# Moving the next batch's capped attention from the expert layer to the two uncapped attentions before it

## The chip, the cores and the metric

The kernel runs on one core of one Trainium2 chip. The time is the device time of one execution in microseconds; lower is better. TensorE (PE in the profile) multiplies matrices, with its weight loads shown apart as PEld; VectorE is DVE, ScalarE is ACT, GpSimd is POOL, and SyncE (SP) issues the transfers. Each engine takes its own instructions strictly in the order of the program and waits on semaphores for the others.

## The reference, cut to what matters

Four batches of 1024 tokens of 256 numbers pass eight layers, each closed by adding the layer's input and normalising:

```python
x = _layernorm(x + _L0_attn_ref(x, ...))   # capped: 16 heads of 16, 4 key heads, rotary, rms norms
x = _layernorm(x + _L0_ffn_ref(x, ...))    # ternary weights, gelu
x = _layernorm(x + _L1_attn_ref(x, ...))   # convolution and scan
x = _layernorm(x + _L1_ffn_ref(x, ...))    # silu gate
x = _layernorm(x + _L2_attn_ref(x, ...))   # retention
x = _layernorm(x + _L2_ffn_ref(x, ...))    # uncapped: 16 heads of 16, 16 key heads
x = _layernorm(x + _L3_attn_ref(x, ...))   # uncapped: 8 heads of 32, one key head, rotary, rms norms
x = _layernorm(x + _L3_ffn_ref(x, ...))    # shared expert and 8 experts, top 2
```

The capped attention takes `softmax(50 * tanh(scores / 50)) @ v` under a causal mask, the uncapped ones `softmax(scores) @ v`. The capped scores need no maximum; the uncapped ones are first reduced to a row maximum, which is subtracted.

## The kernel before

Tokens lie in 8 tiles of 128, so a head has 36 causal blocks of 128 by 128. All stages of a batch follow each other with a barrier of all engines between two blocks of code (the exit of a block or a `Core`). The batches 0 to 2 are one loop (`nc.Fori(0, B - 1)`); the last batch is written out after it (`more` is false there).

The first batch's capped attention runs alone (`Front`, named `first`). Then each batch runs: the closing of the capped attention (`close_layer` c0), the ternary layer (c1), the scan (c2), the gated layer (c3), the retention (c4), and what this text calls the rear: the projection p2, the 16-head attention a2, its closing c5, the projection p3, its norms and rotation r3, the 8-head attention a3, and its closing c6. Each of these is alone on the chip. After the rear the batches 0 to 2 run `Experts` (h3) beside the next batch's `Front` (`next`: projection, norms, 16 capped heads), and the last batch runs `Experts` alone.

Two programs run beside each other by `weave`: each is a generator that yields a planned time before every piece of an engine's work, and `blend` writes out the piece with the lowest time next. The order on each engine is thus fixed when the kernel is built; `stamps` stretches one program's planned times.

In the uncapped `attention` (a2, a3) a head passes five score tiles of up to eight blocks (`Sp`, two tiles of 1024 columns in PSUM) and, two heads ahead, twelve maxima tiles of up to four blocks (`S1`, two tiles of 512). ScalarE exponentiates a score tile (L703), VectorE reduces a maxima tile (L759) and at the head's end splits the maxima in three bf16 parts (L767 to L774). TensorE turns those parts (L585) and ScalarE copies them under the queries (L708). Queries and keys are cast by ScalarE (L710), split in bf16 parts by GpSimd (L447 to L456), turned by TensorE through the bank `TP` (L516) and copied back by VectorE (L746). `weigh` (L612) multiplies with the values, VectorE takes the sums (L788), TensorE turns them (L622) and VectorE divides (L795, L797). Heads run in a loop, four to a pass.

The capped attention (`CappedAttention`) has five score tiles of 1024 columns a head, two in PSUM; ScalarE takes tanh (L1303) and then exp (L1310) of each. Its turnings and its turned sums share one bank.

The experts' weights pass a ring of two buffers. The first two parts are loaded beside p3 (`fill=ring`), as is the next batch's transposed input. With `shared=True` (beside `Front`) the experts' sums share the two banks of the gate and up products; alone they have two of their own.

Of the kernel before, what the change touches and what calls it, by code (L numbers as in the profile page):

```python
# [27 lines left out]
P = 128  # L28
# [836 lines left out]

class Project:
# [165 lines left out]
class CappedAttention:  # L1032


    D, NH, K0, ROWS, GW, NG, NSL, NPB, LAG = 16, 16, 256, 96, 32, 4, 2, 4, 2

    def __init__(self, nc, c, core, name, norm, QK, V, SVT, Y, consts, banks, when):
# [4 lines left out]
        self.SEG = segments(SEG0, self.NG, self.place)  # L1042
# [8 lines left out]
        self.Pb = [sb(f"P{i}", [P, SEG0 * P]) for i in range(self.NPB)]  # L1051
        self.Sp = [x[:, 0:SEG0 * P] for x in banks[0:2]]
        self.TP = banks[2][:, :].bitcast(BF16)
        self.TO = banks[2][:, 0:self.NSL * P]
        self.O = banks[3]
# [25 lines left out]
    def vector(self, dve):  # L1081
# [53 lines left out]
        for n in range(NH + 1):  # L1135
# [13 lines left out]
            if n:  # L1149
                yield self.seg(n, 4)  # L1150
                divide(n - 1)
# [45 lines left out]
    def tensor(self, pe):  # L1197
        nc, NS, NH = self.nc, self.NS, self.NH

        def turn(x, i):  # L1200
            if x[0] == "q":
                pe.wait_ge(self.q_stacked, x[1] + 1)
                if x[1] >= 3:
                    pe.wait_ge(self.y_done, x[1] - 2)
            else:
                pe.wait_ge(self.k_stacked, x[1] + 1)
                if x[1]:
                    pe.wait_ge(self.y_done, 4 * x[1] - 2)
            if i:
                pe.wait_ge(self.untangled, i)  # L1210
# [3 lines left out]
            last.then_inc(self.turned, 1)  # L1214

# [45 lines left out]
        def turn_out(n):  # L1261
            pe.wait_ge(self.o_taken, n + 1)
# [3 lines left out]
            last.then_inc(self.o_turned, 1)  # L1266

# [4 lines left out]
        for n in range(NH + 1):  # L1272
            after = self.split(n + 1) if n + 1 < NH else []
            for s in range(NS):
# [7 lines left out]
                if s >= self.LAG and n < NH:  # L1282
                    weigh(n, s - self.LAG)
                if s < self.LAG and n:
                    weigh(n - 1, NS - self.LAG + s)
                if s == 3 and n:
                    if after:
                        pe.wait_ge(self.untangled, after[-1][1] + 1)
# [24 lines left out]
class Front:  # L1313
# [3 lines left out]
    def __init__(self, nc, c, core, name, raw, low, raw_loaded, W, Y, consts, e50, rope, pace):  # L1317
        sb = lambda n, shape, dt=F32: c.enter_context(sbuf(nc, f"{name}_{n}", shape, dt))
        banks = [c.enter_context(psum(nc, f"{name}_bank{i}", [P, CH * n], F32)) for i, n in enumerate((2, 2, 1, 1))]
        QK, V = sb("qk", [P, NT, 320]), sb("v", [P, NT, 64])  # L1320
        SV, SVT = sb("sv", [P, NT, 4, 32]), sb("svt", [P, 4, 2])
        with ExitStack() as early:
# [4 lines left out]
            ps = banks[3][:, 0:8].rearrange("p (h s) -> p h s", h=4)  # L1327
# [3 lines left out]
                                         lambda g: pace(33.0 + 2.7 * g))  # L1331
# [199 lines left out]


# [394 lines left out]
def build(nc, dram, out):  # L1927
    USED.clear()
    ctx = ExitStack()
    with ctx:  # L1930
# [30 lines left out]
        with ExitStack() as c, Core(nc) as core:  # L1961
            raw, low = raw_and_low(nc, c, "first_xt", [P, KC, T])
            xt_sent = core.sem("first_xt_sent")
# [913 lines left out]
```

## Time and profile before

| what | us |
|---|---|
| median of three runs (lowest, highest) | 4217.72 (4213.1, 4241.57) |
| the profiled execution | 4253.49 |
| its span, first to last instruction | 4251.8 |
| PE, DVE, ACT, POOL busy, share of the span | 81%, 56%, 46%, 23% |
| granted TensorE clock, mean | 0.897 |

Busy shares are means over stages with different limits, so the windows below go by stage. In a window's row stand its limits and length, then for each engine the busy time and the count of instructions, then the granted clock as a share of full speed and the share of the DMA engines. A matmul's modelled end includes the emptying of its pipeline, so matmuls that follow closely count a little over what they need.

### The profile page before, as it was taken

How to read it: one execution, taken by the hardware profiler on the slowest of the kernel's cores; microseconds unless marked ns; L12 is line 12 of the kernel's file. 1: busy time of each engine (PE TensorE's matmuls, PEld its weight loads, DVE VectorE, ACT ScalarE, POOL GpSimd, SP SyncE). 2: the span in 40 equal slices, each digit the busy share in tenths (PEclk: the TensorE clock that was granted, in tenths of full speed). 3: DMA queues.
4: the chain of work that ended last, by engine and by line, in shares of the span. 5: the costliest groups of instructions: out<-in, count | busy, mean ns of one | idle time of the engine just before them, and what ended most of it. 6: DMA issues, size and time to landing. Idle time of an engine off the chain costs nothing. (4 is left out here: it accounts for less than half of the span.)

```text
span 4251.8 us, 80658 instructions
## 1 busy us (share of the span) xinstructions
PE 3450.7 (81%) x30440; PEld 2509.3 (59%) x30546; DVE 2382.5 (56%) x5530; ACT 1960.0 (46%) x3124; POOL 957.8 (23%) x1688
## 2 busy tenths in 40 slices
PE   0678978697997887869898798887889879786998
PEld 0455755475765565547666575564666557555676
DVE  5326558565444566755554545866454364585656
ACT  1684236443665334634367423553446643264431
POOL 2300114223220203321321011323132102143212
PEclk9898989798998798969899889897999879798899
DMA  8001000100211100010120100001012110001012
GB/s 306 12 21 60 6 1 1 53 2 31 76 33 41 60 6 1 1 52 2 53 71 29 63 26 6 2 13 41 1 68 66 46 60 6 1 2 43 1 53 95
DMA packets 52147, 160.29 MB, mean 38 GB/s; under 512 B 7718, under 2 KB 9128, under 8 KB 47176
## 3 DMA queue, kind: packets, MB, share of 16 engines
q1 hardware_dynamic: 51784, 155.41, 10.2%
q8 instruction: 233, 3.82, 0.4%
q14 instruction: 130, 1.06, 0.1%
HBM read 132.71 MB, written 22.68 MB: 37 GB/s over the span
## 5 line engine op out<-in xcount | busy, mean ns | idle before, releaser
L759 DVE TENSOR_REDUCE a_MX<-a_S 128x1 f32<-128x512 f32 (+2 forms) x864 | 445.8, 551 | 79.5 <-PE a_S L576 61.1
L703 ACT ACTIVATE a_P<-a_S 128x1024 f32<-128x1024 f32 (+1 forms) x360 | 333.8, 939 | 301.5 <-PE a_S L549 301.4
L572 PE MATMUL a_S<-a_KT,a_QT 96*128 96x512 bf16 (+2 forms) x864 | 303.0, 362 | 65.4 <-DVE a_MX L759 55.6
L1303 ACT ACTIVATE next_a_P<-next_bank 128x1024 f32<-128x1024 f32 (+1 forms) x240 | 225.3, 939 | 237.8 <-PE next_bank L1231 196.9
L549 PE MATMUL a_S<-a_QT,a_KT 99*128 99x128 bf16 (+6 forms) x1680 | 291.8, 281 | 3.8 <-ACT a_P L703 2.6
L2653 POOL TENSOR_TENSOR h_hl<-h_g,h_hh 128x512 fp32r<-128x512 f32 (+1 forms) x102 | 131.0, 1285 | 453.3 <-DVE h_hh L119 453.3
L1310 ACT ACTIVATE next_a_P<-next_a_P 128x1024 f32<-128x1024 f32 (+1 forms) x240 | 231.4, 966 | 0.0
L612 PE MATMUL a_O<-a_P,a_Vh 128*32 128x128 f32 (+1 forms) x5184 | 225.2, 276 | 3.6 <-POOL a_P L313 1.2
L313 POOL TENSOR_SCALAR_AFFINE_SELECT a_P<-a_P 128x128 f32<-128x128 f32 (+2 forms) x360 | 126.4, 363 | 377.5 <-ACT a_P L703 357.1
L612 PEld LDWEIGHTS a_O<-a_P,a_Vh 128*32 128x32 f32 (+1 forms) x5184 | 182.0, 118 | 24.0 <-issue 11.4
L1255 PE MATMUL next_bank<-next_a_P,next_a_Vh 128*32 128x128 f32 x3456 | 152.0, 292 | 54.2 <-ACT next_a_P L1310 38.2
L572 PEld LDWEIGHTS a_S<-a_KT,a_QT 96*128 96x128 bf16 x864 | 85.9, 100 | 185.6 <-DVE a_MX L759 140.5
L1512 ACT ACTIVATE c_rs<-c_mv,eps 128x1 f32<-128x1 f32 x168 | 49.4, 294 | 294.4 <-DVE c_mv L1472 291.5
L549 PEld LDWEIGHTS a_S<-a_QT,a_KT 99*128 99x128 bf16 (+1 forms) x1680 | 137.3, 99 | 79.3 <-issue 19.0
L2701 DVE SCALAR_TENSOR_TENSOR h_g<-h_g,h_pg 128x512 f32<-128x512 f32 (+1 forms) x102 | 70.0, 686 | 192.4 <-ACT h_g L2630 191.6
L1255 PEld LDWEIGHTS next_bank<-next_a_P,next_a_Vh 128*32 128x32 f32 x3456 | 85.0, 113 | 94.0 <-ACT next_a_P L1310 46.2
L1471 DVE BATCH_NORM_STATS2 c_st<-c_ps 128x6 f32<-128x256 f32 x120 | 51.8, 431 | 157.4 <-PE c_ps L1425 157.2
L576 PE MATMUL a_S<-negqb,ident 128*128 128x128 bf16 x576 | 137.2, 238 | 0.0
L1231 PE MATMUL next_bank<-next_a_QT,next_a_KT 128*128 128x128 bf16 (+3 forms) x774 | 134.6, 270 | 0.0
L1626 POOL TENSOR_TENSOR f1hl<-f_g,f1hh 128x512 fp32r<-128x512 f32 x48 | 62.2, 1296 | 249.4 <-DVE f1hh L119 249.4
L2568 PE MATMUL h_pg<-XTh,f3uph 128*128 128x512 f32 x204 | 94.3, 462 | 23.5 <-DVE h_g L2701 16.7
L1425 PE MATMUL c_ps<-X,s_identf 128*128 128x256 f32 x240 | 87.4, 451 | 30.7 <-PEq L1645 26.7
(1145 smaller groups left out, 10002.4 us busy)
## 6 DMA issues: line engine op xcount, KB each, us to landing
h_shares<-gates SPq DMA_DIRECT2D x48, 256.0 KB, 4.4
f3uph<-cut_wup_h SPq DMA_DIRECT2D x12, 768.0 KB, 5.6
f3upl<-cut_wup_l SPq DMA_DIRECT2D x12, 768.0 KB, 7.2
f_w0f<-tern_w0f SPq DMA_DIRECT2D x6, 1024.0 KB, 6.7
f3dnh<-cut_wdn_h SPq DMA_DIRECT2D x15, 384.0 KB, 3.4
f3dnl<-cut_wdn_l SPq DMA_DIRECT2D x15, 384.0 KB, 4.0
X<-in_x SPq DMA_DIRECT2D x8, 512.0 KB, 3.7
out_tokens<-X SPq DMA_DIRECT2D x8, 512.0 KB, 2.6
```

Source lines behind the costliest of these rows:

```text
L313: return nc.gpsimd.affine_select(p, p, [[0, len(blocks)], [1, P]], ALU.is_ge, instead, base=0, channel_multiplier=-1)
L549: last = nc.tensor.matmul(dst, KT[0:r, u if kper else 0, j, kb * P:(kb + 1) * P], QT[0:r, u, j, qb * P:(qb + w) * P], start=first, stop=en ...
L572: last = nc.tensor.matmul(dst, QT[0:ROWS, u, 0, qb * P:(qb + 1) * P], KT[0:ROWS, u if kper else 0, 0, a * P:e * P], start=True, stop=(e <= ...
L576: last = nc.tensor.matmul(dst[:, (e - a - 1) * P:(e - a) * P], ident[:, :], negq[:, :], start=False, stop=True, skip_group_check=True)
L612: last = nc.tensor.matmul(O[gr * GW:(gr + 1) * GW, sl * P:(sl + 1) * P], v, p, start=(s == 0 and r == 0), stop=True, skip_group_check=True)
L703: nc.scalar.activation(Pb[(u * NS + s) % NPB][:, 0:w], src[:, 0:w], ACT.Exp, scale=50.0 if cap else scale).then_inc(exp_done, 1)
L759: nc.vector.tensor_reduce(MX[:, qb, (a // 4):(a // 4) + 1], S1[(u * NC + ci) % 2][:, 0:(e - a) * P], AX.X, ALU.max).then_inc(mx_taken, 1)
L1231: last = nc.tensor.matmul(dst, self.KT[:, n // 4 % 2, kb * P:(kb + 1) * P], self.QT[:, n % 2, qb * P:(qb + w) * P], start=True, stop=qb != kb,
L1255: last = nc.tensor.matmul(self.O[gr * self.GW:(gr + 1) * self.GW, sl * P:(sl + 1) * P], self.Vh[:, n // 4 % 2, kb, :], self.Pb[g % self.NP ...
L1303: nc.scalar.activation(self.Pb[g % self.NPB][:, 0:w], self.Sp[g % 2][:, 0:w], ACT.Tanh, scale=0.25 / 50.0).then_inc(self.tanh_done, 1)
L1310: nc.scalar.activation(p, p, ACT.Exp, scale=50.0).then_inc(self.exp_done, 1)
L2653: self.nc.gpsimd.tensor_tensor(self.H[1][k % 2][0:r, j, :], self.G[n % self.SLOTS][0:r, :], f32(self.H[0][k % 2][0:r, j, :]), ALU.subtract ...
```

## The change

For the batches 0 to 2 the next batch's `Front` is woven with a new `Rear` and no longer with `Experts`, which then runs alone, in the form that only the last batch had (`shared=False`). The last batch keeps its old rear.

- `Rear` holds p2, a2, c5, p3, r3, a3 and c6 as generators (`Resident`, `KeyAttention`, `TurnedClose`, `KeyNorm`) in one block: no barriers between them, heads written out, no loop.
- PSUM has eight banks: a ring of three banks of 512 columns for the rear, which score tiles and maxima tiles pass in one fixed order, one bank for its sums, two of 512 columns for the capped scores, one for the capped sums, and one `Turner` bank for every turning of either program. Who turns next waits until the last user's copy out is done (`claim`, `until`).
- Score tiles therefore have four blocks instead of eight: nine tiles a head, in both kinds of attention.
- In `KeyAttention` the casts of queries and keys move from ScalarE to GpSimd (`split`).
- `TurnedClose` works on pairs of tiles, with two square roots a layer instead of eight. `KeyNorm` starts on the first three tiles while p3 goes on.
- The capped heads' planned times are stretched: of 16 heads 6.6 lie in the plan's stretch of a2, 4 between the two attentions, and 5.4 in that of a3 (13.5 planned units a head from unit 33; the marks are at 122, 176 and 249).
- The weights of the ring are loaded at the start of the experts' block instead of beside p3. The weights `wa` and the next input are loaded beside the retention, `w2` alone where both were.

```diff
-        self.Pb = [sb(f"P{i}", [P, SEG0 * P]) for i in range(self.NPB)]
+        self.Pb = [sb(f"P{i}", [P, blocks * P]) for i in range(self.NPB)]
+class Turner:
+    def claim(self, pe):
+        if self.released:
+            pe.wait_ge(*self.released)
+    def until(self, sem, n):
+        self.released = sem, n
...
+class KeyAttention:
+    ROWS, BLOCKS, NS, NPB, AHEAD, INFLIGHT = 96, 4, 9, 6, 3, 4
+    GROUPS = {1: (-1, (6, 7, 8)), 4: (0, (0, 1, 2)), 7: (0, (3, 4, 5))}
+    CHUNKS_AT = (2, 1, 1, 2, 1, 1, 2, 1, 1)
...
+    def wait_tile(self, pe, use):
+        k = self.at[use] - len(self.ring)
+        if k >= 0:
+            kind, n, i = self.uses[k]
+            if kind == "seg":
+                pe.wait_ge(self.exp_done, n * self.NS + i + 1)
+            else:
+                pe.wait_ge(self.mx_taken, n * self.NC + i + 1)
...
+                yield self.step(n, s)
+                if n < NH:
+                    scores(n, s)
+                    for i in self.chunks_of(n, s):
+                        maxima(n + 2, i)
+                if s in self.GROUPS:
+                    d, segs = self.GROUPS[s]
+                    if 0 <= n + d < NH:
+                        weigh(n + d, segs)
+                if s == 1 and n + 1 < NH:
+                    turn_maxima(n + 1)
+                if s == 2 and n + self.AHEAD < NH:
+                    turn_part(n + self.AHEAD, 0)
+                if s == 3 and n:
+                    turn_out(n - 1)
+                if s == 5 and n + self.AHEAD < NH:
+                    turn_part(n + self.AHEAD, 1)
...
+        def split(st, src, high, third, low, rest):
+            links(nc.gpsimd.tensor_copy(st[:, :, high, :], src.unsqueeze(2).broadcast_to(two)))
+            links(nc.gpsimd.tensor_copy(st[:, :, third, :], src))
+            links(nc.gpsimd.tensor_tensor(self.RQ[:, :, :], src, st[:, :, 0, :], ALU.subtract))
+            links(nc.gpsimd.tensor_copy(st[:, :, low, :], self.RQ[:, :, :].unsqueeze(2).broadcast_to(two)))
+            links(nc.gpsimd.tensor_tensor(st[:, :, rest, :], self.RQ[:, :, :], st[:, :, low.start, :], ALU.subtract))
...
+            p2 = Resident(nc, core, name + "_p2", XT, WA, [wa_ready], ring + [O], [[(QK, 0, 512)], [(V, 0, C)]],
+                          at((0, 0.0), (8, 17.0)))
+            a2 = KeyAttention(..., at((-12, 17.0), (0, 40.0), (144, 193.0), (148, 197.0)), D=16,
+            c5 = TurnedClose(..., at((0, 197.5), (9, 218.0)))
+            p3 = Resident(..., at((0, 218.5), (8, 229.0)), SQ)
+            n3 = KeyNorm(..., at((0, 222.0), (2, 230.0), (3, 240.0)))
+        a3 = KeyAttention(..., at((-12, 241.0), (0, 260.0), (72, 386.0), (76, 391.0)), D=32, NH=8, k0=256,
+        c6 = TurnedClose(..., at((0, 391.5), (9, 412.0)))
...
+                ahead = Front(nc, c, core, "next", raw, low, (xt_sent, 16), both("w0qkv"), Y0, (ident, identf, negk),
+                              e50, ROPE[0], stamps((0.0, 0.0), (33.0, 40.0), (122.0, 195.0), (176.0, 255.0), (249.0, 385.0),
+                                                   (255.0, 395.0)), turner, 4)
+                behind = Rear(nc, c, core, "rear", X, XT, W, spare, YT, Vh, wa, (wa_sent, 32), both("w3"), (ident, identf, negq),
+                              ROPE[1], eps, turner, lambda s: s)
+                    def _(pe):
+                        weave(behind.tensor(pe), ahead.tensor(pe))
...
-                        weave(moe.tensor(pe), ahead.tensor(pe))
+                    if more:
+                        for p in range(2):
+                            ring.load_up(sp, p)
+                            ring.load_down(sp, p)
+                    weave(moe.sync(sp))
+                    weave(moe.tensor(pe))
```

## Rows read from the trace of the kernel before

**Rows 1.** Windows by stretch of the first rear: busy us and counts, clock granted to TensorE, DMA.

```profile
core 0: us, PE busy (x) PEld busy (x) DVE busy (x) ACT busy (x) POOL busy (x), PEclk, DMA share, GB/s
558.80:613.00 54.20, 35.86 (x196) 24.51 (x197) 22.11 (x45) 14.17 (x37) 12.13 (x29) 0.73 0.00 1
613.00:773.00 160.00, 143.12 (x2079) 94.57 (x2076) 127.14 (x310) 102.27 (x141) 60.86 (x164) 0.98 0.01 2
773.00:860.00 87.00, 49.66 (x247) 34.90 (x246) 44.65 (x98) 25.73 (x72) 20.77 (x25) 0.65 0.17 64
860.00:958.30 98.30, 97.00 (x1132) 73.64 (x1130) 58.43 (x135) 47.56 (x54) 22.25 (x52) 0.98 0.01 2
958.30:979.10 20.80, 17.10 (x81) 13.16 (x82) 10.06 (x42) 12.54 (x33) 0.00 (x0) 0.92 0.00 1
```

**Rows 2.** Windows: first and last of three blended expert stretches; the last batch's experts.

```profile
979.10:1316.00 336.90, 284.15 (x2675) 211.17 (x2705) 161.27 (x347) 187.15 (x249) 87.39 (x130) 0.92 0.16 52
...
3047.50:3381.20 333.70, 284.22 (x2675) 211.35 (x2705) 161.26 (x347) 187.16 (x249) 87.42 (x130) 0.92 0.15 51
...
4078.30:4251.80 173.50, 154.88 (x832) 123.03 (x832) 103.89 (x214) 30.03 (x51) 44.10 (x34) 0.96 0.28 90
```

**Rows 3.** Windows of one head each: uncapped 16, uncapped 8, capped.

```profile
652.20:662.70 10.50, 9.32 (x138) 6.17 (x137) 8.95 (x23) 6.72 (x11) 4.29 (x12) 1.00 0.01 2
...
872.40:885.50 13.10, 13.06 (x156) 9.97 (x154) 9.58 (x22) 6.54 (x8) 3.74 (x8) 1.00 0.00 1
...
163.90:172.35 8.45, 6.43 (x111) 4.06 (x110) 2.44 (x8) 8.45 (x11) 2.51 (x6) 1.00 0.01 2
```

**Rows 4.** Groups by line and shape in the first rear's 16-head attention.

```profile
L759 DVE TENSOR_REDUCE a_MX<-a_S 128x1 f32<-128x512 f32 x96 | 63.2, 684 | 2.6 <-PE a_S L572 2.1 <-PE a_S L576 0.4
...
L708 ACT ACTIVATE a_QT<-a_TP 3x1024 bf16<-3x1024 bf16 x16 | 16.3, 1017 | 0.7 <-PE a_TP L585 0.3
...
L746 DVE COPY a_KT<-a_TP 96x1024 bf16<-96x1024 bf16 x16 | 11.0, 686 | 11.2 <-PE a_TP L516 11.1
...
L703 ACT ACTIVATE a_P<-a_S 128x512 f32<-128x512 f32 x16 | 9.6, 600 | 7.5 <-PE a_S L549 7.5
```

**Rows 5.** Waits between 660 and 692 us: total, times, longest.

```profile
PEld a_S L572 <- DVE a_MX L759: 5.0, 10, 0.7
```

**Rows 6.** Windows inside the first blended expert stretch.

```profile
979.10:1059.00 79.90, 59.54 (x313) 46.30 (x315) 46.73 (x88) 24.46 (x53) 30.03 (x50) 0.81 0.12 40
...
1059.00:1279.00 220.00, 208.41 (x2173) 155.20 (x2201) 107.06 (x231) 138.16 (x164) 57.35 (x81) 1.00 0.17 53
...
1279.00:1316.00 37.00, 16.20 (x194) 9.67 (x192) 7.47 (x30) 24.53 (x32) 0.00 (x0) 0.65 0.23 75
```

**Rows 7.** Timeline of VectorE at the end of one head: start, us.

```profile
870.07 0.17 DVE L767 TENSOR_REDUCE a_M<-a_MX 128x8 f32<-128x16 f32 x1
...
871.00 0.17 DVE L774 TENSOR_TENSOR a_MS<-a_M,a_MS 128x8 bf16<-128x8 f32 x1
```

**Rows 8.** Largest operation of GpSimd in the next batch's rotation, 995 to 1048 us.

```profile
L956 POOL TENSOR_TENSOR next_qk<-next_qk,next_rot 128x640 f32<-128x640 f32 x1 | 1.5, 1532 | 0.1
```

**Rows 9.** Timeline: first matmul of the 8-head projection.

```profile
796.27 0.61 PE L217 MATMUL p_ps<-h_w,XTh 128*128 128x320 f32 x1 [3.44 <-PEq L112]
```

**Rows 10.** Timeline of ScalarE in the closing after the 16 heads.

```profile
778.72 1.28 ACT L1512 ACT_TABLE_LOAD   x1
```

**Rows 11.** DMA issues beside the 8-head projection: KB, us to landing.

```profile
f3upl<-cut_wup_l SPq DMA_DIRECT2D x1, 768.0 KB, 8.5
```

**Rows 12.** Chain that ended last, its first pieces: start, us.

```profile
4078.35 4.51 PE h_acc L2520 x12
...
4084.19 1.60 PE h_pgx L2568 x6
```

**Rows 13.** Timeline at the turn of the batch, ScalarE and TensorE.

```profile
1304.75 1.57 ACT L1310 ACTIVATE next_a_P<-next_a_P 128x1024 f32<-128x1024 f32 x2
...
1315.96 0.90 PE L1399 MATMUL c_yp<-s_identf,Y 128*128 128x128 f32 x3 [7.36 <-issue]
```

More of the change, by code:

```diff
@@ L862, in tile_places, with __init__ @@
     return {t: (x // NG, x % NG) for x, t in enumerate(order)}
+class Turner:
+    def __init__(self, bank):
+        self.bank, self.released = bank, None
+    def claim(self, pe):
[3 more added lines that the diff above has]
+        self.released = sem, n
 class Project:
@@ L1050, in __init__ @@
         self.RC = sb("RC", [P, self.NSL, self.NG])
-        self.Pb = [sb(f"P{i}", [P, SEG0 * P]) for i in range(self.NPB)]
[L1052 to L1055, printed above, removed]
+        self.Pb = [sb(f"P{i}", [P, blocks * P]) for i in range(self.NPB)]
+        self.Sp = [x[:, 0:blocks * P] for x in banks[0:2]]
+        self.TP = turner.bank[:, :].bitcast(BF16)
+        self.TO = turner.bank[:, 0:self.NSL * P]
+        self.O = banks[2]
         self.cast, self.q_stacked, self.k_stacked, self.pool_link = S("cast"), S("q_stacked"), S("k_stacked"), S("pool")
@@ L1281, in tensor @@
                     turn(*after[-1])
[L1282 to L1285, printed above, removed]
+                d, segs = self.groups.get(s, (0, ()))
+                if 0 <= n + d < NH:
+                    for x in segs:
+                        weigh(n + d, x)
                 if s == 3 and n:
-                    if after:
-                        pe.wait_ge(self.untangled, after[-1][1] + 1)
                     turn_out(n - 1)
@@ L2296, in middle @@
-def middle(nc, whole, b, dram, W, WH, X, XT, ident, negq, negk, diag, NA, eps, WS, w_sent, w_loads, dense, hidden, tok):
+            if not more:
+                key_attention(nc, core, W, X, XT, ident, negq, eps, both("w3"), ROPE[1], ring, dense)
+            given = rows(out, b * NT, NT)
+            next_x = (dram["x"][:, NT:B * NT, :][:, bass.ds(b * NT, NT), :], x_loaded) if more else None
+            moe = Experts(nc, c, core, "h3", ring, X, XT, identf, both("wr"), W["idx"][:, :], eps,
+                          scratch["gates"], given, next_x, lambda s: s, False)
@@ new lines, in batch, with _ @@
+            with nc.Block() as block:
+                @block.sync
+                def _(sp):
+                    if more:
+                        for p in range(2):
+                            ring.load_up(sp, p)
+                            ring.load_down(sp, p)
+                    weave(moe.sync(sp))
+                @block.tensor
+                def _(pe):
+                    weave(moe.tensor(pe))
+                @block.vector
+                def _(dve):
+                    weave(moe.vector(dve))
+                @block.scalar
+                def _(act):
+                    weave(moe.scalar(act))
+                @block.gpsimd
+                def _(pool):
+                    weave(moe.gpsimd(pool))
@@ L2339, in middle, with recurrent_attention @@
             close_layer(nc, core, "c4", X, XT, identf, eps, product, light=True)
+def recurrent_attention(nc, whole, W, X, XT, ident, negq, eps, wa, wa_sent, dense):
+    identf = W["identf"]
+    with Core(nc) as core:
         with ExitStack() as c:
```

775 lines of the change are left out of this document (685 added, 90 removed).

## The prediction

> **What bounds the kernel now.** I read the windows by stage first, because the page's shares (PE 81%, DVE 56%, ACT 46%) are means over stages with different limits. The first rear takes 420.3 us, the sum of its five stretches [rows 1]: a start of 54.2 (p2 and what a2 needs before its first exponential), the a2 heads 160.0, a middle of 87.0 (c5, p3, r3 and what a3 needs first), the a3 heads 98.3, and c6 with 20.8. The reader is to see TensorE's column. In the two stretches of heads it is busy for 143 of 160 and 97 of 98; in start and middle for 36 of 54 and 50 of 87, and there the granted clock is 0.73 and 0.65. So heads are bound by TensorE, and the two joints by chains through all engines.
>
> A single head shows it closer [rows 3]: an a2 head takes 10.5 us with TensorE busy 9.3 and VectorE 9.0, an a3 head 13.1 with TensorE busy 13.06. What a2 lacks is a maxima bank: TensorE's loads waited 5.0 us in 32 for VectorE's reduction [rows 5]. A capped head alone takes 8.45 us, all of them ScalarE, with TensorE busy 6.4.
>
> Then the stretch that the change takes apart. Experts beside a `Front` take 336.9 and 333.7 us, first and last of three, say 335.3 [rows 2]; alone they take 173.5. Inside the blend [rows 6] 220 us are dense (TensorE 208), but the first 80 have TensorE at 60 and a clock of 0.81, and in the last 37 the leftover capped heads run alone on ScalarE, TensorE at 16, clock 0.65. So hiding the `Front` costs some 160 us a batch now. The change pays if it costs less beside the rear.
>
> **The change part by part.** Batches 0 to 2 change, so everything counts three times; the last batch and the first `Front` (same tiles, other order of a few waits) I take as unchanged, by at most 2 us either way.
>
> *Experts alone.* The last batch gives 173.5 [rows 2]. Its weights had come beside p3; now the ring is filled from the start of the block. The second transfer of the first part landed 8.5 us after its issue, behind another transfer [rows 11], and the first product follows the routing by 5.8 us (4084.19 less 4078.35) [rows 12]: 2.7 exposed, bounds 0 and 8.5. The turn to the next batch takes 9.6 us from the last exponential's end (1306.3) to c0's first product (1315.96) [rows 13], part of which the 173.5 already holds; I add 6, bounds 0 and 9.6. Together 182. Break-even for the woven rear is thus 420.3 + 335.3 - 182 = 574 us (the rear taken from end to end).
>
> *The a2 heads.* Work removed from their path: the ScalarE casts, which is not what ends last. Work added: 6.6 capped heads at 6.4 us of TensorE are 42 us. If only TensorE counted, 143 + 42 = 185 us. But the banks change. Before, scores had two tiles of 1024 and maxima two of 512; now both pass three tiles of 512 in one order, and all turnings share one bank. I walked one head through its nine steps with the durations of the rows: exponential of 512 columns 0.60, reduction of 512 columns 0.68, copy of turned parts 0.69, copy of the maxima 1.02 [rows 4], and 1.1 from the first to the end of the last of the five operations that split the maxima [rows 7]. New or longer waits of TensorE, which stop everything queued behind them on TensorE, capped work too: the turning of keys behind the 1.02 copy of the maxima, about 0.8 (work of 0.5 stands between); the turning out behind the 0.69 copy, 0.3; the third maxima tile of a head behind the last reduction and the split, 1.0; and four places where a tile is wanted 0.3 before its exponential or reduction is over, 1.2. That is 3.3, on a need of 8.7 (9.3 less the modelled tails), so 12.0 a head where 10.5 is now. A head's share of capped work is 0.41 x 6.4 = 2.6; I let 0.4 of it fall into the waits: 14.2. Sixteen are 227, less 5 for the last two, which have no maxima ahead: 222. Bounds: 185 where the waits swallow nothing and cost nothing, 260 by the rival below.
>
> *The a3 heads.* The same walk gives waits of 3.0 on 13.1 less tails of 0.5, so 15.6. The share of capped work is 0.68 x 6.4 = 4.3, of which 1.0 falls into waits: 18.9. Eight are 151, less 7 for the last two: 144, bounds 97 + 35 = 132 and 174.
>
> *The start.* It loses a barrier and gains clock; such a barrier costs TensorE 3.4 us elsewhere [rows 9]. I take 8 off. But GpSimd now casts as well as splits, and in the same order run the rotation and the value sums of the next batch (its largest operation takes 1.5 us [rows 8]; all of GpSimd's work in the blended experts' first 80 us is 30 [rows 6]), and VectorE's rotation stands in the same queue as the first maxima. Of some 25 us on GpSimd and 20 on VectorE I let 18 reach the path: 64, bounds 50 and 72.
>
> *The middle.* Three barriers and the low clock go (minus 13), r3 starts on three tiles. Four capped heads run here: their 34 us of ScalarE fit, but c5 and r3 wait in line behind them on ScalarE and VectorE (plus 10), and GpSimd casts the first heads of a3 (plus 4). 88, bounds 75 and 100. c5's square roots stand among exponentials; one load of the other table took 1.28 us [rows 10], and I take none beyond the tens above. The Trainium skill, page "ScalarE: Activation LUTs", section "Table sets: the hidden batching unit", says that exponentials and square roots lie in different sets and that a switch costs about 2.7 us with its drain, so that they should be batched by set; this change mixes them. By the row three more loads would add 4 us to the middle, by the page 8, and the time would be 12 to 24 us longer.
>
> *The end.* c6 in pairs, behind the drained last head: 25, bounds 21 and 28.
>
> The sum is 64 + 222 + 88 + 144 + 25 = 543. Against 574 that is 31 a batch, 93 in all. Casts on GpSimd cost nothing in the heads: it is busy for 4.3 of 10.5 us [rows 3] and would be for about 6 of 14; if they were late, the masks behind them on GpSimd, and so `weigh`, would wait. The moved loads of `wa` and the input lie beside the retention and are wanted after it: nothing, at worst the 8.5 us of one load [rows 11]. The profiled span was 4251.8 and would be 4159; the median of the runs shown lies 34 us below the span, so 4217.7 less 93 is 4125.
>
> **The rivals.**
>
> *Capped work fills the waits.* Where one program waits, the other's work stands next in the queue. For it: 208 of 220 us busy in the dense stretch beside the experts [rows 6]. Against it: an in-order queue fills a wait only if the filler stands before it. It gives 56 + 195 + 79 + 134 + 22 = 486, so 88 a batch, 4217.7 - 264 = 3954.
>
> *It only breaks even.* Nothing of the capped work falls into waits, and the joints grow to their bounds: a2 232, a3 156, start 68, middle 92, end 26 = 574, so 4218. For it: that is just what hiding a `Front` costs now.
>
> *The ring waits for a busy ScalarE: slower.* A score tile's exponential stands behind tanh and exponential of a capped tile, 0.60 each. Each such meeting (3.7 in an a2 head, 6.1 in an a3 head) holds a third of the ring, and TensorE stops at the third use after it. At 0.6 us a meeting an a2 head takes 16.4 and an a3 head 22.6: 64 + 257 + 92 + 174 + 27 = 614, 40 a batch slower, 4338. It decides once a meeting costs more than about 0.3 us on average. Against it: ScalarE would be busy for only some 10 of 14 us in an a2 head (6.7 less the casts, plus 0.41 x 8.45).
>
> **How the numbers follow.** The forecast (a woven rear of 515 to 560) has 0.44, filling 0.18, break-even (560 to 588) 0.22, slower 0.16. One per cent, 42 us, is about what a measurement of this kernel can tell from no change; that is 14 us a batch, so 560 and 588 are the limits: faster 0.62, same 0.22, slower 0.16. The range goes to 3985 below (the lower half of filling is left out) and 4275 above (a rear of 593; most of the slower rival is left out).
>
> **What would show it.** In the new profile the woven rear should take about 543 us and the experts about 182. An a2 head should take 14 us with TensorE busy for some 11 to 12 and waits on the ring's release by VectorE and on the turner's bank; 12 would say filling, 16 with waits released by ScalarE's exponential would say the slower rival. The granted clock should be 1.00 through both stretches of heads. The start should show GpSimd as the last releaser. The prediction is wrong if the waits of TensorE in the heads are under 2 us or over 5 a head, or if the experts alone take over 190.

## The result, and the profile after

The changed kernel takes 4305.59 us (median of four, 4298.03 to 4308.79) beside 4224.89 for the kernel before (4213.1 to 4241.57): ratio 1.0185, 95% interval 1.0144 to 1.0227, so it is slower, by 1.4 to 2.3%. The profiled execution's span is 4301.0 us where that of before was 4251.8. That execution of the kernel before was some 30 us slower than its median, so the spans differ by 49 us where the medians differ by 81, and what is set against windows of before below may show too little of the loss. The windows of the first rear and of the experts behind it, cut at the same events as [rows 1] and [rows 2]:

```profile
566.90:649.00 82.10, 51.69 (x324) 39.37 (x325) 47.37 (x86) 16.24 (x44) 42.94 (x86) 0.71 0.00 1
649.00:876.40 227.40, 186.11 (x2876) 124.69 (x2883) 142.70 (x354) 158.42 (x276) 88.96 (x240) 0.99 0.01 2
876.40:982.30 105.90, 72.35 (x767) 53.73 (x772) 51.94 (x119) 64.35 (x130) 30.22 (x53) 0.86 0.00 1
982.30:1121.40 139.10, 128.78 (x1707) 94.35 (x1711) 67.33 (x159) 95.39 (x172) 32.41 (x84) 1.00 0.01 2
1121.40:1156.90 35.50, 20.81 (x127) 16.20 (x124) 10.04 (x30) 10.80 (x21) 0.41 (x1) 0.77 0.00 1
1156.90:1337.70 180.80, 155.19 (x832) 122.99 (x832) 103.96 (x214) 31.32 (x52) 44.14 (x34) 0.94 0.37 122
```

Beside the forecast, and beside the new rear without anything woven into it (the first experiment below, its end without the 3.5 us to the experts' first product):

| stretch | before | forecast | after | new rear alone |
|---|---|---|---|---|
| start | 54.2 | 64 | 82.1 | 52.2 |
| a2 heads | 160.0 | 222 | 227.4 | 184.0 |
| middle | 87.0 | 88 | 105.9 | 89.3 |
| a3 heads | 98.3 | 144 | 139.1 | 111.2 |
| end | 20.8 | 25 | 35.5 | 31.7 |
| rear | 420.3 | 543 | 590.0 | 468.4 |
| experts | 173.5 (last batch) | 182 | 180.8 | 182.4 |

The two stretches of heads take 366.5 us where 366 were forecast, and the experts 180.8 where it was 182. All of the 47 us that are missing lie in the joints: 18 in the start, 18 in the middle, 10.5 in the end, each beyond the bounds that the forecast gave it (72, 100 and 28). Rear and experts together are 770.8 us where 757.2 stood before (420.3 and 336.9); in the second and third batch they are 771.9 and 772.6.

What the joints look like: TensorE's timeline in the start (start, length, what, and in brackets the idle time ahead and what ended it),

```profile
609.12 1.09 PE L1773 MATMUL turning<-ident,rear_a_Ks 128*96 128x128 bf16 x8 [6.43 <-POOLq L2046]
...
643.62 1.06 PE L1225 MATMUL turning<-ident,next_a_Ks 128*96 128x128 bf16 x8 [7.80 <-DVE rear_a_KT L1933]
```

and GpSimd's in the middle:

```profile
930.40 2.26 POOL L1631 TENSOR_TENSOR rear_qk<-rear_qk,cosw 128x512 f32<-128x512 f32 x2
939.00 0.42 POOL L1178 TENSOR_TENSOR next_a_RQ<-next_qk,next_a_Qs 128x128 f32<-128x128 f32 x1 [6.34 <-DVE next_a_Qs L1113]
...
940.58 1.41 POOL L1635 TENSOR_TENSOR rear_qk<-rear_qk,rear_rot 128x576 f32<-128x576 f32 x1 [0.18 <-POOL next_a_Qs L1180]
```

The last product of p2 ends 35.8 us after its first (566.9 to 602.7), because the next batch's projection stands between its tiles; the first turning then waits for GpSimd's split, a later one for VectorE. In the middle GpSimd stood idle for 6.34 us with r3's next step ready behind a capped head's split, which waited for VectorE's cast.

TensorE's waits in the 227.4 us of the a2 heads (total, times, longest):

```profile
PE rear_ring L1822 <- ACT over_w L1921: 10.3, 16, 1.0
PE rear_ring L1798 <- ACT over_w L1921: 10.1, 16, 1.1
...
PE rear_ring L1798 <- DVE rear_a_MX L1941: 2.7, 9, 0.5
```

The reader is to see that TensorE waits 23 us for the ring here and that ScalarE's exponential ends 20 of them.

### The profile page after: what moved, and what is told of

It is laid out like the page before. It is cut to its first block and busy times, and to the rows that moved or that the text cites. A ratio compares the mean times of both kernels' runs of the same rounds, so it can differ in the third digit from the quotient of the medians.

```text
span 4301.0 us, 80695 instructions
## 1 busy us (share of the span) xinstructions
PE 3419.1 (79%) x31100; PEld 2511.9 (58%) x31170; DVE 2381.9 (55%) x5488; ACT 1920.1 (45%) x3441; POOL 1064.8 (25%) x1982
## 5 line engine op out<-in xcount | busy, mean ns | idle before, releaser
L1941 DVE TENSOR_REDUCE rear_a_MX<-rear_ring 128x1 f32<-128x512 f32 (+2 forms) x864 | 453.7, 552 | 312.2 <-PE rear_ring L1802 254.1
L1921 ACT ACTIVATE over_w<-rear_ring 128x512 f32<-128x512 f32 x648 | 376.5, 600 | 208.4 <-PE rear_ring L1822 206.7
L1316 ACT ACTIVATE next_a_P<-next_bank 128x512 f32<-128x512 f32 x432 | 262.8, 608 | 218.0 <-PE next_bank L1244 167.8
L1822 PE MATMUL rear_ring<-rear_a_QT,rear_a_KT 99*128 99x128 bf16 (+2 forms) x2016 | 303.7, 262 | 40.8 <-ACT over_w L1921 40.1
L1798 PE MATMUL rear_ring<-rear_a_KT,rear_a_QT 96*128 96x512 bf16 (+2 forms) x864 | 268.7, 348 | 65.0 <-ACT over_w L1921 42.4
L313 POOL TENSOR_SCALAR_AFFINE_SELECT over_w<-over_w 128x128 f32<-128x128 f32 (+1 forms) x408 | 137.7, 343 | 730.5 <-ACT over_w L1921 723.2
L1323 ACT ACTIVATE next_a_P<-next_a_P 128x512 f32<-128x512 f32 x432 | 275.2, 637 | 0.0
L1822 PEld LDWEIGHTS rear_ring<-rear_a_QT,rear_a_KT 99*128 99x128 bf16 x2016 | 145.7, 98 | 121.1 <-ACT over_w L1921 64.6
L759 DVE TENSOR_REDUCE a_MX<-a_S 128x1 f32<-128x512 f32 (+3 forms) x288 | 148.7, 552 | 26.1 <-PE a_S L576 19.9
L703 ACT ACTIVATE a_P<-a_S 128x1024 f32<-128x1024 f32 (+1 forms) x120 | 111.3, 939 | 99.6 <-PE a_S L549 99.5
```

The costliest lines, as they stand in the source:

```text
L313: return nc.gpsimd.affine_select(p, p, [[0, len(blocks)], [1, P]], ALU.is_ge, instead, base=0, channel_multiplier=-1)
L759: nc.vector.tensor_reduce(MX[:, qb, (a // 4):(a // 4) + 1], S1[(u * NC + ci) % 2][:, 0:(e - a) * P], AX.X, ALU.max).then_inc(mx_taken, 1)
L1316: nc.scalar.activation(self.Pb[g % self.NPB][:, 0:w], self.Sp[g % 2][:, 0:w], ACT.Tanh, scale=0.25 / 50.0).then_inc(self.tanh_done, 1)
L1323: nc.scalar.activation(p, p, ACT.Exp, scale=50.0).then_inc(self.exp_done, 1)
L1798: last = nc.tensor.matmul(dst, self.QT[0:self.ROWS, n % self.INFLIGHT, 0, qb * P:(qb + 1) * P], self.k_tile(n, 0)[0:self.ROWS, a * P:e * P ...
L1822: last = nc.tensor.matmul(tile[:, a * P:(a + w) * P], self.k_tile(n, j)[0:r, kb * P:(kb + 1) * P], self.QT[0:r, n % self.INFLIGHT, j, qb * ...
```

## The experiments

Ratios are to the kernel before on the same chip; its median was 4216.92, 4243.6, 4239.42 and 4219.35 in the four comparisons, so microseconds from two comparisons differ by up to 0.6% for no other reason. Ratios from two comparisons don't agree more closely: the run without roots below, whose windows are those of the changed kernel or longer, has 1.0122 where the changed kernel had 1.0185. I therefore read small effects from the windows, and these vary too: in runs that leave them as they are, the first a2 heads took 227.4 to 231.0 (granted clock 0.99 and 0.97) and the end with its one bank 34.0 to 37.1. Two theories stood at the outset. Order: each joint is a chain through four in-order queues, and the pieces of the other program stand ahead in them. Form: the new rear is longer by itself, through its ring of three small banks, the one turning bank, and the closings in pairs.

**The rear alone, the capped attention behind it** (`e1_front_after`).

```diff
-   stamps((0.0, 0.0), (33.0, 40.0), (122.0, 195.0), ...)
+   lambda x: 1000.0 + x
```

> The next batch's capped attention runs after the rear in the same block instead of woven into it, so the new form of the rear stands alone. In the changed kernel the first rear's start took 84.4 us, its middle 105.9 and its end 31.9, where the kernel before took 54.2, 87.0 and 20.8. Theory A (order: capped pieces stand ahead of the rear's own on the engines): alone, the joints fall back to about 54, 87 and 21, the a2 heads to about 165 and the a3 heads to about 102, a rear of some 430. Theory B (form: one turning bank, pairs of tiles, casts on GpSimd make the rear itself longer): start 66 or more, middle 98 or more, end 29 or more, a rear of 470 or more. The capped attention alone with tiles of 512 should take 200 to 215, so the whole is about 4450 by A and 4570 by B.

Median 4502.49, ratio 1.0685 (1.0664 to 1.0707). Its first rear, and the capped attention behind it in the last row:

```profile
560.40:612.60 52.20, 36.30 (x193) 25.89 (x193) 24.64 (x53) 7.08 (x10) 17.34 (x44) 0.70 0.00 1
612.60:796.60 184.00, 153.76 (x2165) 97.63 (x2165) 126.69 (x310) 98.46 (x159) 76.68 (x212) 0.97 0.01 2
796.60:885.90 89.30, 50.07 (x259) 36.81 (x254) 45.42 (x92) 19.28 (x47) 24.77 (x36) 0.63 0.00 1
885.90:997.10 111.20, 104.18 (x1135) 71.95 (x1136) 58.41 (x133) 49.06 (x79) 28.36 (x75) 0.97 0.01 2
997.10:1028.80 31.70, 21.08 (x102) 16.45 (x98) 8.52 (x26) 9.76 (x19) 0.41 (x1) 0.77 0.00 1
1028.80:1218.10 189.30, 133.82 (x1969) 84.62 (x1968) 56.89 (x132) 158.91 (x323) 46.10 (x96) 0.92 0.01 2
```

Neither theory holds everywhere. Start and middle are about as short as before when nothing stands between, so it is the weave that makes them long; whether by order or by plain work, the runs on the start and the middle tell. The end and both stretches of heads are long without any capped work: form. In the middle the form costs too, and gives back. Where p3 starts, with TensorE's wait in c5 ahead of it (the second line is that of the kernel before):

```profile
828.99 0.63 PE L1576 MATMUL rear_ring<-h_w,XTh 128*128 128x320 f32 x1 [1.42 <-DVE XTl L2235]
PE c_tp L1391 <- ACT X L1490: 1.4, 1, 1.4
PE rear_o L2160 <- DVE XTl L2235: 7.9, 3, 4.8
```

p3's first product comes 32.4 us after the a2 heads (828.99 less 796.6), where before, behind a barrier, it came after 23.3 [rows 1, 9]: c5 in pairs costs 9.1 more than that barrier gives back, and TensorE's wait ahead of its last turnings, which share one bank, is 6.5 longer. From there to a3's first exponential it is 56.9 instead of 63.7, so 6.8 come back.

The accounts can now be drawn up, by these profiles. The new form costs 51.6 us a batch (468.4 and 3.5 to the experts, against 420.3). Woven into it, a `Front` of 189.3 costs 118.1 (590.0 less 471.9); beside the experts it cost 163.4 (336.9 less 173.5) [rows 2]. So the new place is better by 45, and the form, with 7 more for the experts, eats more than that.

**What makes the form long: the ring or the turning bank.** Both runs go on from the one above, where the two capped score banks are idle. One lends them to the ring (`e6_alone_ring_of_five`), the other to the turnings (`e7_alone_three_turners`).

```diff
-   ring = [... for i in range(3)]
+   ring = [... for i in range(3)] + ahead.banks[0:2]
```

> As the run with the capped attention behind the rear, but score and maxima tiles of the rear pass five banks instead of three (the two capped score banks are idle there and are lent). That run had the a2 heads at 184.0 and the a3 heads at 111.2 us, where the kernel before had 160.0 and 98.3. If the short ring is what made them longer (2.2 us a head by the prediction's walk), a2 falls to about 165 or below and a3 to about 101. If it is the single turning bank or the fixed costs of nine small tiles instead of five, a2 stays above 178 and a3 above 108.

```diff
-   self.turner.claim(pe)      # in turn_maxima, turn_out
+   self.t_max.claim(pe)
+   self.t_out.claim(pe)
```

> As the run with the capped attention behind the rear, but the turning of the maxima and the turning out have banks of their own (the two idle capped score banks). If the shared turning bank made the heads longer (1.1 us a head by the prediction's walk), a2 falls from 184.0 to about 166 and a3 from 111.2 to about 102. If it is the ring of three, both stay within 4 us.

One execution each, 4387.99 and 4464.46 us, so only the windows are read. Heads with the ring of five, then with three turning banks (a2 and a3 each):

```profile
619.50:775.40 155.90, 143.21 (x2165) 95.99 (x2165) 123.95 (x310) 98.19 (x159) 76.67 (x212) 0.98 0.01 2
...
865.00:966.10 101.10, 97.56 (x1134) 72.60 (x1136) 57.28 (x133) 48.95 (x79) 28.27 (x75) 0.99 0.01 2
```

```profile
613.10:792.40 179.30, 150.78 (x2165) 96.53 (x2165) 125.61 (x310) 97.13 (x159) 77.10 (x212) 0.98 0.01 2
...
879.60:989.50 109.90, 105.02 (x1137) 72.40 (x1138) 57.89 (x133) 49.04 (x79) 28.50 (x75) 0.97 0.01 2
```

The ring it is: 28.1 and 10.1 us a batch, against 4.7 and 1.3 for the turning bank. Nine small tiles a head are no burden on balance, since with five banks a2, its casts now on GpSimd, is at 155.9, under the 160.0 of before. TensorE's waits in the a2 heads say the same. With three banks and nothing woven in:

```profile
PE rear_ring L1798 <- DVE rear_a_MX L1941: 9.3, 15, 0.7
PE turning L1773 <- ACT rear_a_QT L1908: 7.2, 12, 0.6
PE rear_ring L1798 <- ACT over_w L1921: 4.9, 15, 0.9
PE rear_ring L1822 <- ACT over_w L1921: 3.2, 14, 0.3
```

With five banks the turning's wait comes first, and the three rows of the ring are gone:

```profile
PE turning L1774 <- ACT rear_a_QT L1909: 7.2, 12, 0.6
```

**One ring of five for both programs** (`e10_shared_ring`). In the woven kernel the two capped score banks join the ring while heads of both run; each claim waits for whatever used that bank last. In the middle the capped tiles keep to their two.

```diff
+class SharedRing:
+    def take(self, pe, key, sem, n, capped=False):
...
+            b = self.i % len(self.banks)
+            self.i += 1
+        if self.released[b]:
+            pe.wait_ge(*self.released[b])
+        self.released[b], self.where[key] = (sem, n), self.banks[b]
```

> Score tiles of both programs and the maxima tiles pass one ring of five banks (in the middle the capped tiles keep to their two). With the rear alone two more banks took a2 from 184.0 to 156 and a3 from 111.2 to 101. Theory (the short ring costs the same in the woven rear): a2 falls from 227.4 to 200 to 210 and a3 from 139.2 to 125 to 132, so 25 to 35 a batch, about 4215. Rival (in the woven heads the waits for the ring are already filled by capped work, TensorE's need of both programs is the bound): a2 stays above 220 and a3 above 135, less than 10 a batch, 4275 or more.

Median 4192.6, ratio 0.9896 (0.987 to 0.9921). Its heads:

```profile
643.50:844.10 200.60, 178.19 (x2876) 125.22 (x2882) 140.02 (x354) 156.98 (x276) 88.69 (x241) 0.99 0.01 2
...
949.90:1082.60 132.70, 127.28 (x1709) 94.88 (x1713) 66.91 (x159) 95.11 (x172) 32.26 (x84) 1.00 0.01 2
```

26.8 and 6.4 us shorter (a3 was expected at 125 to 132); rear and experts are 736.3, 34.5 less. The ring's shortness was not hidden by the capped work: what it costs alone it costs woven, at least in a2. The capped tiles pass five banks too here, and what they gain by that was not separated. This alone makes the change a gain.

**Where the capped heads lie** (`e2_no_heads_between`, `e8_more_between`). Only the planned times differ: no capped head in the middle, or 6.5.

```diff
-   (122.0, 195.0), (176.0, 255.0)
+   (155.0, 193.0), (155.01, 262.0)     # e2
+   (100.0, 195.0), (188.0, 257.0)      # e8
```

> The planned times of the capped heads jump from the end of a2 to the start of a3, so none lies in the middle (9.0 in a2, 7.0 in a3). Theory A: the middle falls from 105.9 to about 90, the two stretches of heads take the 4.3 heads at 6.4 us of TensorE each, 28 more together; some 12 us a batch worse, about 4338. Theory B (the middle is long by its own form): the middle stays at 100 or more, 22 or more a batch worse, about 4370. If the heads still have waits that capped work fills, the 28 is nearer 10, and the kernel is 6 us a batch better than the changed one, 4285.

> The planned times put 5.0 capped heads beside a2, 6.5 in the middle and 4.5 beside a3 (6.4, 4.3 and 5.1 were measured in the changed kernel). Theory (TensorE's need of a capped head, 6.4 us, is paid in full beside the heads, in the middle only 4.2 as 18 for 4.3 heads): 2.1 heads moved save 13 and cost 9, so 4 a batch, about 4293. Rival (the middle is bound by the in-order queues, and each further head costs its 11 us of ScalarE there): 10 a batch worse, about 4335.

Medians 4345.18, ratio 1.0315 (1.0298 to 1.0333), and 4313.74, ratio 1.0155 (1.0126 to 1.0184). a2, middle and a3 without heads between, then with more of them:

```profile
643.40:886.20 242.80, 201.60 (x3183) 136.74 (x3180) 148.40 (x367) 180.09 (x321) 91.79 (x247) 0.99 0.01 2
886.20:974.30 88.10, 48.82 (x258) 35.96 (x255) 45.40 (x92) 20.32 (x50) 24.77 (x36) 0.66 0.00 1
974.30:1128.00 153.70, 143.76 (x1934) 104.69 (x1932) 70.65 (x173) 110.32 (x204) 36.36 (x94) 0.97 0.01 2
```

```profile
651.00:870.50 219.50, 181.11 (x2709) 120.53 (x2714) 138.95 (x340) 143.38 (x247) 85.04 (x231) 0.97 0.01 2
870.50:994.20 123.70, 89.80 (x1029) 63.93 (x1029) 58.64 (x140) 86.87 (x172) 36.48 (x65) 0.88 0.00 1
994.20:1129.50 135.30, 125.49 (x1620) 91.41 (x1623) 63.72 (x152) 88.13 (x159) 30.85 (x81) 0.98 0.01 2
```

Without heads the middle is 88.1, that of the rear alone, and the heads take 30.0 more (15.4 and 14.6): 7 us for each of 4.3 heads beside the heads, 4.1 in the middle (17.8). As theory one had it. The next 2.3 heads put there cost 17.8 in the middle, 7.6 each, and give back 11.7, so rear and experts grow (778.8 and 776.3 against 770.8 and 771.9). The plan's four heads were about right; my four microseconds of gain were not.

**The start** (`e3_projection_later`, `e13_front_from_40`, `e5_ones_early`). The next batch's projection 17 planned units later; all of the next batch from 40 on; the ones written early.

```diff
-   (0.0, 0.0), (33.0, 40.0)
+   (0.0, 17.0), (33.0, 57.0)           # e3
+   (0.0, 40.0), (33.0, 80.0)           # e13
-   if (n, x) == (2, 0): ... memset(self.KT[ROWS:ROWS + 3, i, 0, :], 1.0)
+   yield self.when(-12); ... memset(...)   # e5
```

> The next batch's projection and norms are planned 17 us later, behind p2 and not between its tiles; the heads start at 57 instead of 40 in the plan. Theory A: p2, woven with the other projection, took 35.5 us where alone it takes 17.2, so the start falls from 84 to about 66 to 70, and the whole to about 4250. Rival (the start ends on the chain of GpSimd and VectorE, whichever projection is first): the start falls by 5 or less, the whole stays at 4290 or above.

> Nothing of the next batch is planned before 40, so its projection and norms stand beside the first a2 heads. The start should be that of the rear alone, 52 to 55 instead of 82. Theory (the surplus is a cost of order in the start: two chains through one queue each): start and a2 together fall from 309.5 to about 298, the rear alone's 236.5 and TensorE's need of 6.4 heads and a projection, 41 and 17; the whole about 4270. Rival (the work is paid in full wherever it stands, and the heads have no room for GpSimd's and VectorE's part): start and a2 together stay at 307 or more, the whole at 4295 or more.

> VectorE writes the rows of ones (four copies in a2, one in a3, 0.91 each) before the projection is over instead of between the first maxima and the turned parts of the third head, where TensorE was seen to wait 7.8 us for VectorE. If that queue holds the start: the start falls by 4.5 to 6, the middle by 1, 16 to 20 in all, about 4287. If GpSimd's casts end last anyway: the start falls by less than 2, the whole stays at 4300 or above.

Medians 4285.56, 4330.26 and 4287.93; ratios 1.0164 (1.0144 to 1.0183), 1.0262 (1.0245 to 1.028) and 1.0117 (1.0092 to 1.0142). Start and a2 heads of the first, then of the second:

```profile
562.30:632.70 70.40, 45.36 (x245) 34.30 (x245) 36.69 (x73) 16.89 (x44) 26.51 (x64) 0.77 0.00 1
632.70:870.00 237.30, 195.25 (x2962) 130.92 (x2961) 151.34 (x367) 158.02 (x276) 101.74 (x262) 0.95 0.01 2
```

```profile
558.70:610.90 52.20, 36.29 (x193) 25.82 (x193) 24.63 (x53) 7.10 (x10) 17.34 (x44) 0.70 0.00 1
610.90:879.00 268.10, 211.54 (x3007) 143.55 (x3013) 166.24 (x387) 169.06 (x310) 113.05 (x283) 0.93 0.01 2
```

Moved behind p2, the projection takes 11.7 off the start, to 70.4, about as theory A had it (66 to 70), and puts 9.9 on the heads, which neither theory had. Moved out of the start altogether, it takes 29.9 off and puts 40.7 on. There the rival holds, and more than it said: in both places tried, most of the start's surplus or more comes out beside the heads. The early ones took 1 us off the start (82.1 to 81.1) and 1.3 off the middle: moved to the front of VectorE's queue, they made the first turnings wait longer for VectorE (9.9 us where it was 4.9) and a later one less (3.2 for 7.8). So the second theory's sign came, though the median is that of the first, 4287.

What the surplus of the start is made of, TensorE's waits tell. In the changed kernel's start (566.9 to 649.0) a row stands that the rear alone can't have; the two rows under it are the rear's own, without anything woven in (560.4 to 612.6):

```profile
PE next_bank L901 <- POOL next_xt L934: 6.8, 7, 1.2
PE turning L1773 <- DVE rear_a_KT L1933: 9.4, 3, 6.3
PE turning L1773 <- POOLq L2046: 4.6, 1, 4.6
```

Of the 29.9 us that the weave adds, 15.4 are TensorE's own work (51.69 less 36.30), of which the next batch's projection (L901) is 10.3. TensorE's idle time grows by the other 14.5 (30.4 for 15.9): 6.8 are waits of the projection for GpSimd between p2's tiles, and the waits behind p2, in the turnings above all, go from 15.7 to 23.4. So the waits of 6.43 and 7.80 shown with the result are for the most part the rear's own.

**The middle and the end** (`e12_r3_first`, `e9_no_roots`, `e4_two_banks`). r3 and a3's first parts ahead of the capped casts in the plan; the roots left out; two banks in turn for the last turnings of a closing.

```diff
-   at((0, 222.0), (2, 230.0), (3, 240.0)) ... at((-12, 241.0), ...)
+   at((0, 222.0), (2, 230.0), (3, 232.0)) ... at((-12, 233.0), ...)   # e12
-   ACT.Sqrt
+   ACT.Identity                                                       # e9
-   if j: pe.wait_ge(self.taken, j)
+   if j > 1: pe.wait_ge(self.taken, j - 1)                            # e4
+   def out(self, j): return (self.bank, self.banks[1], self.bank, self.banks[2])[j]
```

> In the plan r3's rotation and norms end at 232 instead of 240 and a3's first parts start at 233 instead of 241, so the capped heads' casts stand behind them on VectorE and GpSimd. In the changed kernel GpSimd stood idle 6.3 us in front of a capped split with r3's rotation queued behind it. Theory (that order holds the middle): the middle falls from 105.9 to 95 to 99, about 4285. Rival (the capped work that is pushed back comes out in the a3 heads): middle and a3 together stay within 4 of 245, 4295 or more.

> The square roots of c5, r3 and c6 are left out (a copy with the same input and output stands in their place, so the values differ), and with them the loads of another table for ScalarE: six of 1.28 us in the first middle and one in the end. If the loads lie on the path: the middle falls by 5 to 8 us and the end by 1.3, 21 to 28 in all, about 4280. If other waits cover them: less than 2 a batch, 4300 or more.

> The last turnings of c5 and c6 use two banks in turn (the sums' bank and a ring bank that is free by then) instead of one. Theory B: in c6 four pairs pass turning 1.08, copy 0.60 and subtraction 0.69 one after the other, 2.6 a pair; with two banks some 1.4, so 3.5 us off each closing, 7 a batch, about 4281. Theory A: c5 waits for capped pieces anyway and keeps its time, only c6 gains: 3.5 a batch, 4291.

Medians 4278.09, 4298.77 and 4290.51; ratios 1.0095 (1.0066 to 1.0124), 1.0122 (1.0094 to 1.015) and 1.0185 (1.0163 to 1.0208). The middle of the first and of the second, and the end of the third (its second batch):

```profile
877.10:977.20 100.10, 69.83 (x767) 51.63 (x772) 53.97 (x119) 64.26 (x128) 31.77 (x53) 0.86 0.01 1
```

```profile
872.60:979.20 106.60, 74.93 (x767) 55.84 (x772) 51.87 (x119) 56.69 (x123) 30.22 (x53) 0.86 0.00 1
```

```profile
2175.10:2204.80 29.70, 18.49 (x126) 14.86 (x122) 9.95 (x30) 10.68 (x21) 0.41 (x1) 0.86 0.00 1
```

The order on VectorE and GpSimd is worth 5.8 us of the middle (100.1, just short of the 95 to 99 expected), and the a3 heads stay at 138.9, so it is not paid back. Six table loads fewer (ScalarE busy for 56.69 instead of 64.35) leave the middle where it was: other waits cover them. The second bank is worth 3 us of the end in the first batch and 6 in the second (32.7 and 29.7 for 35.5). In both, TensorE's wait ahead of the last turnings, 7.9 us in the changed kernel's end as in c5 above, is 3.5 shorter, as theory A had it:

```profile
PE rear_o L2163 <- DVE XTl L2238: 4.4, 1, 4.4
```

The middle, where c5 has the same form, stays at 105.5 to 106.7. So little can't be told from nothing in the ratio.

**The cures together** (`e11_all`: the ring of five, the two banks, the early ones; `e14_all_r3_first`: these and r3's order).

> The ring of five for both programs, two banks for the last turnings of the closings (measured alone: 5 a batch) and the early rows of ones together. If the gains add: 25 to 35 plus 5 plus 5 a batch, 35 to 45, about 4185, which is below the kernel before. If the ring gives nothing in the woven heads: some 10 a batch, 4275.

> The ring of five, two banks for the last turnings, early ones and r3 ahead of the capped casts together. Alone the last one took 5.7 us off each middle. If the terms lie on the path one after the other, they add: the middle 96 to 99 instead of 101.7 to 104.4 without it, some 15 us less than without it in all, a ratio to the kernel before of about 0.979. If the middle then ends on something else: within 5 us of the kernel without it, 0.983.

Median 4169.3, ratio 0.983 (0.9801 to 0.986), and 4161.37, ratio 0.9865 (0.9845 to 0.9884). The first middle of the second:

```profile
847.00:945.80 98.80, 69.00 (x767) 51.40 (x772) 54.06 (x119) 64.09 (x129) 31.72 (x53) 0.88 0.01 1
```

Both beat the kernel before. r3's order takes the middle from 101.7 to 98.8 in the first batch, from 104.4 to 98.9 in the second, and rear and experts of three batches together from 2187.6 to 2172.6, the 15 us that were expected. The two ratios, from different chips, can't confirm a difference that small: the second came out higher than either expectation for it (0.979 and 0.983), though its median is 8 us lower, because the kernel before took 4219.35 on the one chip and 4239.42 on the other.

## Why the prediction was wrong

The forecast was a woven rear of 543 us and a gain of 31 a batch. The rear took 590.0, past the break-even of 574 by 16; the range ended at 593 for the rear, and the median still fell outside it.

*What failed is the costing of the joints: the steps "The start", "The middle" and "The end".* My signs of being wrong watched the heads' waits and the experts, neither of which failed; none watched a joint.

- The start, 64. I took 8 off for a barrier and more clock, and let 18 of GpSimd's and VectorE's work through. Alone, the new start is 52.2 with a clock of 0.70, so 2 came off. The weave added 29.9. The term that I put at nothing is TensorE's: 15.4 us of work for the next batch (51.69 less 36.30), the 10.3 of its projection between p2's tiles above all. My sum priced the capped heads' TensorE time and never that of the projection. The waits for GpSimd and VectorE, of which I let 18 through, grew by 14.5, so that term was near. The projection was not saved by moving it to two other places.
- The middle, 88. Of the 13 us for three barriers and the low clock, 6.8 came, behind p3's first product; ahead of it c5 in pairs, which I gave no cost here, took 9.1 more than the barrier there gave back. So without capped work the middle is 87 to 89, as before. The 14 that I put on for lines and casts was measured at 16.6. The error is the gain and the missing price of c5, not the cost of the weave.
- The end, 25. I expected pairs to cost 4. To the experts' first product the end takes 14.7 more than before (35.5 for 20.8), and alone it is as long (31.7 and 3.5). TensorE waits 7.9 us ahead of the last turnings, where before it waited 1.4, and 4.2 at the change to the experts' block, where it was 1.2: together 9.5. A second bank takes 3.5 of that. The other 5 stay open.

*What held, and what was luck.* The rear's own heads came as forecast: alone, most a2 heads took 12.1 us from first exponential to first exponential (12.0 forecast) and most a3 heads 15.5 (15.6). Woven, these rows of ScalarE begin the fifteenth a2 head and the seventh a3 head:

```profile
858.56 1.08 ACT L1921 ACTIVATE over_w<-rear_ring 128x512 f32<-128x512 f32 x2
1095.73 0.59 ACT L1921 ACTIVATE over_w<-rear_ring 128x512 f32<-128x512 f32 x1
```

So an a2 head takes 15.0 us (858.56 less 649.0, by 14; forecast 14.2) and an a3 head 18.9 (1095.73 less 982.3, by 6; forecast 18.9). The 0.4 of capped work that I let fall into an a2 head's waits did not, and fourteen such heads cost 11 us more than the sum had. The last two heads of either stretch cost 5 to 6 less than it allowed. That the two stretches together meet the forecast to the microsecond is therefore luck. The clock was 0.99 and 1.00, and TensorE was busy for 11.6 of an a2 head, with waits on ring and turnings of 38 us in all rows, 2.4 a head (2 to 5). But what released the ring was ScalarE's exponential, for 20 of 23 us, and not VectorE, as I had put it: that was the slower rival's sign. Within the walk the turning bank got too much (1.1 a head; 0.3 measured) and the ring about what it costs (2.2; 28.1 over 16 heads is 1.8). The experts alone held. The roots' table loads cost nothing on the path, as the sum had it. The Trainium skill, page "ScalarE: Activation LUTs", section "Table sets: the hidden batching unit", gives some 2.7 us for a switch, so that the three more that I counted should have cost the middle 8, an estimate from that page's figure. That a return to the other set costs a load, this trace shows (six in this middle where two stood before, 1.28 each), but here they hid.

*The rivals.* Filling is out: beside the heads a capped head costs 7 us, all of its TensorE time and more. Break-even has the nearest total, 574, but not by its terms: it put the heads at 388 (366.5 measured) and the joints at 186 (223.5). The slower rival named the right mechanism in the heads, the ring behind a busy ScalarE, and it is what one should cure; but its price, 0.6 a meeting, was too high, as the 0.8 of an a2 head over 3.7 meetings comes to 0.2, and it had the joints at 183.

*The change of scale.* Three times 47 is all but one of the 142 us between the forecast span (4159) and the profiled one (4301). Another 39 lie between spans and medians: I took 34 off for the kernel before, and the changed kernel's median is 5 above its profiled span. The profiled execution of before, 4253.49, was at the upper end of what that kernel does (4209 to 4254 in the comparisons above); the changed kernel's runs stay within 4298 to 4309. Why the kernel before spreads more was not tried.

## What to carry to other kernels

When two programs share PSUM, count the banks that each loses before anything else: five banks shared by both programs, where the rear had three of its own, turned this change from 1.9% slower to 1.0% faster, and the ring's price could be read off a run of one program alone in its new form. Price the joints of a weave as carefully as its loops: every engine's work of the moved program that falls there, TensorE's included, and take no gain for a barrier until a run without the weave shows it. And where a generator fixes the order, look for an idle engine whose next ready step stands behind another program's wait: moving it forward in the plan cost nothing here and gave some 5 us a batch.

## What was not expected of the hardware

A tiny operation of VectorE can take as long as what GpSimd does beside it. In the start of the changed kernel, VectorE's timeline and GpSimd's over the same stretch:

```profile
620.67 1.51 DVE L1952 SCALAR_TENSOR_TENSOR rear_a_M<-rear_a_M,rear_a_MS 128x8 f32<-128x8 f32 x1
622.21 0.98 DVE L1953 CAST rear_a_MS<-rear_a_M 128x8 bf16<-128x8 f32 x1
```

```profile
620.62 1.53 POOL L970 TENSOR_TENSOR next_qk<-next_qk,next_rot 128x640 f32<-128x640 f32 x1
622.21 0.95 POOL L2073 MEMSET over_wa<- 128x1024 f32 x1
```

Eight numbers a partition took 1.51 and 0.98 us, beside GpSimd operations of 1.53 and 0.95; 13 us later the same two lines took 0.17 and 0.18, and of the 24 of the first line in this rear the median is 0.17, so it is rare. It goes the other way too: a cast on GpSimd (L2028) took 2.86 beside VectorE's normalisation, and 0.40 elsewhere. The Trainium skill, page "Trainium Architecture — The Big Picture", section "What this means for kernel authors", says that VectorE and GpSimd share a pair of ports under an exclusive lock; these rows agree. A weave that moves casts from ScalarE to GpSimd may thus lengthen steps of VectorE; what that cost here was not measured.
